# Dispatch scatters tied one by one to gate products 4 to 23 of the shared expert, in a fused transformer and mixture-of-experts kernel

### What does this kernel compute?

```python
router_logits = x @ gate_w.T                       # 16 experts, top 4 of them
topk_w, topk_idx = jax.lax.top_k(jax.nn.softmax(router_logits), 4)
topk_w = topk_w / topk_w.sum(axis=-1, keepdims=True)
combine = (jax.nn.one_hot(topk_idx, 16) * topk_w[..., None]).sum(1)
shared = _silu_mul(x @ shared_gate_up.T, 704) @ shared_down.T
shared = shared * jax.nn.sigmoid(x @ shared_gate_vec.T)
for e in range(16):                                # a scan in the source
    h = _silu_mul(x @ expert_gate_up[e].T, 176)
    sparse += h @ expert_down[e].T * combine[:, e:e+1]
return x0 + gb * (shared + sparse)
```

### What was edited?

The wait ahead of every fourth scatter is replaced with a wait ahead of each of them. Scatter s (counted from 0) now waits for gate product 4 + s * 20 // 64, counted from 1. Scatters 0 to 3 wait for product 4, scatter 26 for product 12, scatters 61 to 63 for product 23. Nothing else is touched; the order on GpSimd stays.

```diff
-        PACE = 4
+        FIRST_PACED, PRODUCTS = 4, NB * NG - 4
         sent = [0]
...
             pool.wait_ge(S["slots"], ready)
             for t in tiles:
-                if sent[0] % PACE == 0:
-                    pool.wait_ge(S["g_ps"], sent[0] // PACE + 1)
+                pool.wait_ge(S["g_ps"], FIRST_PACED + sent[0] * PRODUCTS // (TOPK * NT))
                 sent[0] += 1
                 pool.indirect_dma_start(out=dram["dispatched"], out_offset=bass.IndirectOffsetOnAxis(ap=slot[:, k, t:t + 1], axis=0),
                                         in_=rows[:, t, :], in_offset=None).then_inc(s_sent[t], 16)
```

### What does the profiler show before the change?

How to read it: one execution, slowest core, us unless ns; L and a number is a source line. 1 busy time by engine, 2 the same in 40 slices (tenths; PEclk the granted TensorE clock), 3 DMA queues, 4 the chain that set the end, 5 groups by cost and what they waited for, 6 DMA issues and landing times.

```text
span 587.1 us, 14184 instructions
## 1 busy us (share of the span) xinstructions
PE 533.0 (91%) x4167; PEld 468.8 (80%) x4167; DVE 451.7 (77%) x1135; ACT 308.9 (53%) x787; POOL 348.9 (59%) x427
## 2 busy tenths in 40 slices
PE   5789999999988999998889899976999999999980
PEld 2668888888867988897678688865999999999970
DVE  3679999999743699888886878876666777787774
ACT  4355656656455664554224354566566665655550
POOL 3257888787666463716377678762344466666651
PEclk9899999999999999999889999997999999999995
DMA  8521212213100521311376996845544677676744
GB/s 299 211 93 46 90 53 85 92 47 122 45 1 2 152 74 36 100 46 43 106 241 202 296 288 210 260 138 151 158 139 132 206 202 237 219 226 214 228 125 145
DMA packets 55159, 84.57 MB, mean 144 GB/s; under 512 B 8272, under 2 KB 43472, under 8 KB 54576
## 3 DMA queue, kind: packets, MB, share of 16 engines
q1 hardware_dynamic: 44784, 61.52, 34.6%
q0 software_dynamic: 6864, 18.88, 8.9%
q10 hardware_dynamic: 3440, 3.29, 1.8%
HBM read 53.76 MB, written 27.80 MB: 139 GB/s over the span
## 4 chain that ended last, share of the span: by engine, by line
PE 28%; POOL 9%; DMA 7%; issue 5%; DVE 3%; ACT 0%; POOLq 0%; SPq 0%; DVEq 0%; ACTq 0%
PE bank L2469 13%; POOL dispatched L1719 7%; DMA dispatched<-rows,slot 6%; PE bank L2487 5%; PE bank L2453 3%; PE bank L2489 3%; PE bank L2479 3%; PE bank L2087 1%; DMA ys<-results 1%; POOL results L2286 1%; DMA results<-yb,xe 1%; POOL rows L1709 0%; POOL wsd_lo L1699 0%; DVE wdt L1594 0%; DVE ys L2404 0%
## 5 line engine op out<-in xcount | busy, mean ns | idle before, releaser
L2286 POOL DMA_INDIRECT results<-yb,xe x74 | 71.9, 972 | 68.1 <-ACT yb L2350 57.5
L1719 POOL DMA_INDIRECT dispatched<-rows,slot x64 | 68.5, 1071 | 19.6 <-issue 14.1
L2469 PE MATMUL bank<-wgu_hi,xT_hi 128*128 x158 | 58.7, 371 | 3.3 <-DVE xT_lo L2329 3.2
L2393 DVE TENSOR_TENSOR e_hT_lo<-bank,e_hT_hi 128x256 fp32r<-128x256 f32 x79 | 33.5, 424 | 30.1 <-ACT e_hT_hi L2344 30.1
L2469 PE MATMUL bank<-wgu_lo,xT_hi 128*128 x158 | 51.7, 327 | 0.0
L2469 PE MATMUL bank<-wgu_hi,xT_lo 128*128 x158 | 51.3, 325 | 0.0
L2344 ACT CAST e_hT_hi<-bank 128x256 fp32r<-128x256 f32 x79 | 29.4, 372 | 38.6 <-PE bank L2479 38.1
L619 POOL TENSOR_TENSOR orms<-omse,neghalf 128x16 f32<-128x16 f32 x16 | 47.1, 2944 | 0.2
L768 DVE TENSOR_TENSOR probs<-bank,causal 128x512 f32<-128x512 f32 x64 | 39.7, 683 | 4.9 <-PE bank L963 4.4
L2087 PE MATMUL bank<-h3T_hi,wsg_hi 128*128 128x512 f32 x88 | 37.4, 425 | 4.3 <-DVE hid L1931 2.2
L1780 ACT CAST s_a_hi<-hid 128x512 fp32r<-128x512 f32 (+1 forms) x24 | 14.9, 619 | 48.8 <-DVE hid L1931 42.7
(11 more groups left out here) (253 smaller groups left out, 1912.1 us busy)
## 6 DMA issues: line engine op xcount, KB each, us to landing
xe<-dispatched SPq DMA_DIRECT2D x74, 128.5 KB, 2.4
trig<-t_trig SPq DMA_DIRECT2D x16, 512.0 KB, 3.7
ys<-results SPq DMA_DIRECT2D x15, 512.0 KB, 4.2
wgu_raw<-expert_gu SPq DMA_DIRECT2D x4, 1408.0 KB, 9.6
xt<-L_attn_x SPq DMA_DIRECT2D x32, 128.0 KB, 3.3
dispatched<-table SPq DMA_DIRECT2D x16, 128.5 KB, 4.9
x_rows<-h_all SPq DMA_DIRECT2D x16, 128.0 KB, 2.0
rows<-early SPq DMA_DIRECT2D x16, 128.0 KB, 2.0
```

The lines of the kernel that those rows point to most:

```text
L1719: pool.indirect_dma_start(out=dram["dispatched"], out_offset=bass.IndirectOffsetOnAxis(ap=slot[:, k, t:t + 1], axis=0), in_=rows[:, t, :], ...
L2286: pool.indirect_dma_start(out=dram["results"], out_offset=bass.IndirectOffsetOnAxis(ap=xe[r][:, E:E + 1].bitcast(INT), axis=0), in_=yb[:, ...
L2393: nc.vector.tensor_tensor(hT[1][:, q, :], hT_bank[p][:, 0:2 * P], hT[0][:, q, :].bitcast(F32), ALU.subtract).then_inc(S["h_lo"], 1)
L2469: mm = nc.tensor.matmul(gu_bank[p][:, 0:GU], xT[xn_][:, p, k, :], wgu[wn][:, e, k, :], start=(k == 0 and i == 0), stop=(k == KB - 1 and i ...
```

### How fast was the old version?

| what | value |
|---|---|
| time, median of 3 runs | 583.43 us |
| the profiled execution's own time | 588.96 us |
| its span | 587.1 us |
| TensorE busy in the span | 533.0 us (91%) |
| GpSimd busy in the span | 348.9 us (59%) |
| GpSimd busy, 290 to 390 us, least and most in 10 us | 5.24 and 8.22 us |
| TensorE idle ahead of the first expert transpose (starts 397.46 us) | 3.69 us |
| TensorE's wait for VectorE's `hid` in a first product, 288 to 405 us | 2.2 us |
| DMA share of the 16 engines, 330 to 340 and 340 to 350 us | 0.97 and 1.02 |

### What was expected?

The prediction took GpSimd's queue of scatters, not TensorE, to bound the kernel where the change acts. It summed 583.4 + 5 (later last scatter) - 1 (conversions getting ahead) = 587.4 us, between 584.4 and 590.4 us.

### Faster or slower?

The kernel now needs 1.5% more time.

The kernel after takes 593.61 us (median of 9 runs, 592.25 to 595.82), the kernel before 584.61 us (median of 10 runs, 583.19 to 586.55). The ratio is 1.0154, with a 95% interval of 1.0135 to 1.0173: 9.0 us slower. The forecast was slower by 4.0 us, with 590.4 us as the upper end of the range; the direction is right, and the forecast change is less than half of the measured one.

What follows compares the result with a forecast made beforehand.

Steps and rivals of the forecast that it cites:

- the last scatter starts 5 us later, and up to 1 us of that returns: End of GpSimd's scatter queue: last scatter near 396.3 us, 5 us later, of which weight conversions return up to 1 us.
- The bound and the direction: GpSimd's scatter queue, not TensorE, bounds; a later last scatter delays the end one for one; slower by over 0.2%: 82%.
- Half of the 8 us is made up by scatter 20, because landings are no longer waited for: Queue's start: scatter 0 waits for product 4, 8 us later; about half is made up by scatter 20 without landing waits.
- Scatter 26 waits for product 12, 7.1 us later, and this sets the end: Mid-queue: scatter 26, before at 333.84 us, waits for product 12's end at 340.93 us; after product 12 no gate binds.
- From scatter 26 to 63 the least is 53 us, of 57.5 us, and 2 us is made up: Queue behind scatter 26: 37 steps of 1.26 us plus some 6 us of renumberings; at most 4.5 us recoverable, about 2 expected.
- Product times were taken as fixed: TensorE's gate products: times read from the trace before, product 4 ending near 301.9 us, product 12 at 340.93 us.
- The way to the other side: Early VectorE feeds products faster, `hid` wait of 2.2 us vanishes, product 12 ends near 336.9 us: 582.0 us; faster: 8%.
- Up to 1 us may return, because the weight conversions get ahead: ScalarE and VectorE: weight conversions get ahead during the delay, returning up to 1 us of the 5 us.
- The sum: Whole kernel: 583.4 us base, plus 5 us for the later last scatter, minus 1 us returned, gives 587.4 us.

### Why the prediction had the direction right and the size wrong

The main cause of the measured outcome is that GpSimd's queue of 64 scatters has little slack, and the new waits hold it behind gate products. In the profiled run scatter 0 was held 10.76 us for product 4 and scatter 26 another 1.75 us for product 12. The last scatter started at 399.95 us against 391.32 us, TensorE stood idle 8.1 us instead of 3.7 us for the first expert tile, and the time rose by 9.0 us (ratio 1.0154). With all product numbers lowered by 3 (products 1 to 20 in place of 4 to 23), the same number of waits with the same spacing gave 585.41 us, ratio 1.0012: it is the placing of the waits that costs.

**The step that failed: "the last scatter starts 5 us later, and up to 1 us of that returns".** The path was right and this term was sized too small. The 5 us was the 7.1 us by which scatter 26 would wait for product 12, less 2 us made up behind it. In the profiled run scatter 26 came 10.2 us later, 1.6 us was made up behind it, the last scatter came 8.6 us later (6.7 us counted from gate product 3, which ran before any scatter), and nothing was returned. A kernel that kept only the waits from scatter 26 on, which is the hold that the forecast priced at 4 us, took 592.23 us, 6.9 us more than the kernel before beside it (585.33 us), and scatter 26 stood 10.38 us in front of product 12.

**The bound and the direction: right.** The forecast said that the scatters and not TensorE set the end, and that a later last scatter delays it one for one. In the traces of six kernels (before, after and four variants of the waits) the end came 193.0 to 195.8 us after the last scatter's start, while that start moved between 388.47 and 400.90 us. The path is a narrow one: in the trace with the earliest last scatter (388.47 us) TensorE waited only 0.71 us for the first expert tile, so a still earlier end of the queue would have won little.

**"Half of the 8 us is made up by scatter 20, because landings are no longer waited for": wrong in size, but it did not enter the sum.** The landing waits did shrink, from 5.0 us to 1.6 us in all, but the start came 11.0 us later in the trace and only 2.4 us of it was made up by scatter 20. Of the 11.0 us, 2.0 us is the offset between the two executions, and 1.0 us passed between the end of product 4's matmuls (303.87 us) and the start of scatter 0 (304.86 us), which the forecast put at nothing. With nothing but the start held for product 4, scatter 0 came 8.9 us later; 1.7 us was made up by scatter 20 and 1.7 us by the last scatter. The forecast let scatter 26 be held by product 12 whatever came before it, so a better size here would have left its 4.0 us as it was.

**"Scatter 26 waits for product 12, 7.1 us later, and this sets the end": one of two holds, and undersized.** With no scatter allowed ahead of product 4 and the waits otherwise as in the kernel before, scatter 26 started 7.4 us later with no product in front of it, and the kernel took 593.86 us. With the wait for product 12 and those behind it alone, it took 592.23 us. Either hold is enough, and together they cost hardly more than one. The forecast took the first for mostly healed and the second for the only one left.

**"From scatter 26 to 63 the least is 53 us, of 57.5 us, and 2 us is made up": near by luck.** The forecast added 37 steps of 1.26 us (46.6 us) and 6 us for twelve renumbering copies. In the trace of the kernel before there are ten copies behind scatter 26, which take 3.5 us, 5.3 us goes to scatters that take longer than 0.96 us, and 2.0 us to landing waits; only these last waits were open to be made up. The stretch took 55.9 us in the kernel after, where 55.4 us was forecast. The 1.6 us that was made up is close to the forecast 2 us although its working was not right.

**Product times were taken as fixed: they are not.** The 341 us of product 12 came from one trace. Its first matmul began at 339.52 us in the kernel before, at 342.19 us in the kernel after, and at 337.62 to 341.06 us in the four variants. Of the 2.7 us between before and after, 2.0 us was there at product 3 already (291.19 and 293.15 us), before any scatter had started in either, so that part is a difference between the two executions, and it moved the scatters with it. From product 3 to product 12 took 47.5 to 49.0 us in the six traces. The kernel that held its scatters longest at the start had the shortest of these, so the missing early scatters do not show as what made product 12 late; one trace of each kernel cannot rule out a part of the 0.7 us.

The forecast last scatter (396.3 us) lies 3.7 us before the profiled one (399.95 us). This is 2.0 us of offset, 0.7 us by which product 12 came later behind product 3, 0.4 us from the end of product 12, as the forecast read it, to scatter 26, and 0.5 us in the stretch behind it.

The rows of product 3, first before and then after:

```profile
291.19 0.40 PE L2087 MATMUL bank<-h3T_hi,wsg_hi 128*128 128x512 f32 x1
...
293.15 0.40 PE L2086 MATMUL bank<-h3T_hi,wsg_hi 128*128 128x512 f32 x1
```

**The way to the other side: it did not come.** The forecast had given a small chance to TensorE's 2.2 us wait for VectorE's `hid` vanishing, which would have brought product 12 forward. The wait stayed (one of 2.43 us in front of product 11, 3.1 us in all), and product 12 came later and not earlier:

```profile
PE bank L2086 <- DVE hid L1930: 3.1, 2, 2.4
```

**"Up to 1 us may return, because the weight conversions get ahead": wrong.** From the first expert transpose to the first second product of an expert took 14.2 us before (397.46 to 411.65 us) and 14.3 us after. The two ends in the timeline of TensorE of the kernel after:

```profile
405.49 0.66 PE L2452 MATMUL bank<-ident,xe 128*128 128x128 f32 x2 [8.14 <-DMA xe<-dispatched]
...
419.75 0.38 PE L2486 MATMUL bank<-wda_hi,e_hT_hi 128*128 x1 [0.27 <-DVE wdt L1594]
```

The timeline of ScalarE of the kernel after, through the same wait, shows why:

```profile
396.45 0.59 ACT L1773 ACTIVATE hid<-bank 64x512 f32<-64x512 f32 x1
406.18 0.37 ACT L2323 CAST xT_hi<-bank 128x256 fp32r<-128x256 f32 x1 [9.14 <-PE bank L2452]
406.45 0.62 ACT L1779 CAST s_a_hi<-hid 64x512 fp32r<-64x512 f32 x1
406.97 0.61 ACT L1758 CAST wda_hi<-stage 128x512 fp32r<-128x512 f32 x1
407.61 0.61 ACT L1587 CAST hold<-rows 64x512 fp32r<-64x512 f32 x1
```

The remaining conversions (`wda_hi`, `hold`) stand in ScalarE's program behind the cast of the first transposed tile (`xT_hi`), and wait 9.14 us with it, though their weights are there: the load of `rows` was issued at 374.92 us and took 8.0 us to land, and that of `stage` was issued at 345.8 us and took at most 10.1 us. The Trainium skill, "TensorE: Matmul & The Clock Gate", in its section "Architectural detail: the array is 16× 32×32, not 1× 128×128", calls the queues of ScalarE and VectorE strict FIFO, that is first in, first out; this trace agrees: the next conversion on ScalarE began at 406.45 us, behind the cast at 406.18 us.

**The sum.** Forecast: +5 us at the last scatter, -1 us returned, +4.0 us. In the profiled pair: +6.7 us at the last scatter counted from product 3, nothing returned by the conversions. So 1.7 us of the missing 5.0 us is the delay of the last scatter, and 1.0 us the return. The remaining 2.3 us shows in the medians (+9.0 us) and not inside the pair. The kernel before's profiled execution was 4.4 us over its median and the kernel after's 1.8 us over its own. The trace of the kernel before took 191.9 us from the first expert load to the end, against 189.7 to 190.8 us in the other five, and 57.5 us from scatter 26 to 63, the longest of the six. The forecast carried differences over from this trace. The forecast time of 587.4 us was low by a further 1.2 us because of its base: one set of 3 runs at 583.43 us, where 10 runs gave 584.61 us.

What stays open is how much of the 9.0 us each hold takes in an average execution, and where the 2.3 us lies. The intervals of the kernels with one hold (1.0079 to 1.0183 and 1.0074 to 1.0184) and of the kernel with both (1.0135 to 1.0173) overlap.

### What carries over to other kernels?

A wait added to a queue that is busy back to back up to a hand-over is lost time at the hand-over, unless the queue was going to wait there anyway; count the slack (here 5.0 us of landing waits in 97 us in the kernel before, and 3.3 us in 96 us with the waits moved three products earlier) and not the busy share (59% over the whole span). If a queue must be paced, name events that the trace shows done several microseconds ahead, since such an event can move: gate product 12 began 4.6 us apart in the six traces here, one each of six kernels, and 1.5 us apart when counted from product 3. When two holds stand on one queue, price each alone and do not add them: here either alone cost 1.3% and both 1.5%, so undoing one of them shows almost nothing.

### What was not expected of the hardware?

- A longer idle time of TensorE in front of the experts did not make the stretch behind it longer. After 3.69, 8.14, 9.02, 8.98 and 12.87 us of idle time, the first transpose to the first second product took 14.2, 14.3, 14.3, 13.9 and 14.0 us. Where the first expert tile came after only 0.71 us (products lowered by 3), the granted clock stayed at 1.00 (2.4 GHz) from 390 to 405 us and the stretch took 13.0 us; in the five others the stretch began at 0.50 (1.2 GHz). That the clock is what costs the 1 us is not shown: one trace only kept the high clock.
- The long wait is not what brought the clock down in the kernel after. The granted clock was 0.87 from 394 to 396 us and 0.50 from 396 us on, while TensorE, busy about half of the time since 392 us, still had the shared expert's matmuls; the 8.14 us of idle time began at 397.35 us. The Trainium skill, "TensorE: Matmul & The Clock Gate", section "What's actually happening", lists the same two levels, the lower one for an idle or cold array. The traces agree on the levels, and here the lower one was there before the long idle time. The rows (us, busy time of PE, PEld, DVE, ACT and POOL, granted clock, DMA share, GB/s), first with the products lowered by 3:

```profile
395.00:400.00 5.00, 3.36 (x22) 3.10 (x23) 4.30 (x10) 3.80 (x8) 0.01 (x1) 1.00 0.80 243
400.00:405.00 5.00, 2.64 (x18) 2.12 (x16) 4.04 (x10) 4.44 (x11) 2.79 (x4) 1.00 0.39 125
```

then the kernel after:

```profile
392.00:394.00 2.00, 1.07 (x9) 0.86 (x8) 1.17 (x2) 1.25 (x3) 1.72 (x3) 1.00 0.20 71
394.00:396.00 2.00, 1.12 (x7) 1.12 (x8) 1.86 (x3) 1.95 (x5) 1.39 (x3) 0.87 0.19 67
396.00:398.00 2.00, 1.35 (x7) 1.05 (x5) 1.41 (x3) 1.02 (x2) 1.72 (x3) 0.50 0.37 133
...
400.00:405.00 5.00, 0.00 (x0) 0.00 (x0) 0.00 (x0) 0.00 (x0) 1.43 (x2) 0.50 0.25 79
405.00:410.00 5.00, 2.82 (x13) 2.45 (x13) 2.94 (x5) 3.72 (x7) 0.00 (x0) 0.50 0.63 151
```

- Moving the scatters out of the first 10 us of the stage did not make TensorE's products come sooner. From 300 to 310 us GpSimd was busy 7.67 us before and 4.23 us after, VectorE 8.47 us and 7.70 us, while product 12 began at 339.52 us before and at 342.19 us after, the latest of the six traces.
